# Setup of a graph kernel: the last adjacency block's scaling on Pool, its high part on VectorE

## The edit

The scaling of the last row block moves from VectorE to Pool, which does it after its two operations on d. VectorE still adds that block's diagonal, and then copies its high part; ScalarE no longer does. Two constant tiles of VectorE (`q_pow[0]`, `dt_i`) are written later, and the load of d is issued before those of the activation table and of w. TensorE's powers wait for the two semaphores in place of one.

```diff
+    LAST_ROW, S_COL = T - 1, 3
+    row_done, ph3_done = sem("row_done"), sem("ph3_done")
+
+    def row_block(t):
+        return (p_nat[:, t, :].rearrange("p (u q) -> p u q", u=T), a_nat[:, t, :].rearrange("p (q u) -> p u q", u=T))
...
         pool.wait_ge(d_done, 1)
         pool.tensor_scalar(d_dt[:, :], d_dt[:, :], DT, None, ALU.mult).then_inc(d_done, 1)
+
+        pool.wait_ge(adj_in[LAST_ROW], 16)
+        pool.wait_ge(col_done, S_COL)
+        dst, nat = row_block(LAST_ROW)
+        pool.tensor_scalar(dst, nat, s_col[:, LAST_ROW:T], None, ALU.mult).then_inc(row_done, 1)
...
     def scalar(act):
         act.dma_start(alpha_sb[:, :], alpha.rearrange("(p t) -> p t", t=T)).then_inc(alpha_in, 16)
+        act.dma_start(d_sb[:, :], d.rearrange("(p o) -> p o", o=1)).then_inc(d_in, 16)
...
         act.dma_start(w_sb[:, :], w).then_inc(w_in, 16)
-        act.dma_start(d_sb[:, :], d.rearrange("(p o) -> p o", o=1)).then_inc(d_in, 16)
...
         high_row(2)
         q_copy(0)
-        high_row(3)
...
         def rows(t):
-            dve.wait_ge(adj_in[t], 16)
-            dst = p_nat[:, t, :].rearrange("p (u q) -> p u q", u=T)
-            nat = a_nat[:, t, :].rearrange("p (q u) -> p u q", u=T)
-            col(dve.tensor_scalar(dst, nat, s_col[:, t:t + 1], None, ALU.mult))
+            if t == LAST_ROW:
+                dve.wait_ge(row_done, 1)
+            else:
+                dve.wait_ge(adj_in[t], 16)
+                dst, nat = row_block(t)
+                col(dve.tensor_scalar(dst, nat, s_col[:, t:t + 1], None, ALU.mult))
...
         for t in range(T):
             rows(t)
-        dve.tensor_scalar(q_pow[:, 0, :], ident[:, :], 1.0, None, ALU.mult).then_inc(i_done, 1)
-        dve.tensor_scalar(dt_i[:, :], ident[:, :], DT, None, ALU.mult).then_inc(i_done, 1)
+        dve.wait_ge(p_done, T)
+        dve.tensor_copy(p_h[:, LAST_ROW, :], p_nat[:, LAST_ROW, :]).then_inc(ph3_done, 1)
...
-        dve.wait_ge(ph_done, T)
+        dve.wait_ge(ph3_done, 1)
         dve.tensor_tensor(p_l[:, T - 1, :], p_nat[:, T - 1, :], p_h[:, T - 1, :].bitcast(F32),
                           ALU.subtract).then_inc(pl3_done, 1)
+        dve.tensor_scalar(q_pow[:, 0, :], ident[:, :], 1.0, None, ALU.mult).then_inc(i_done, 1)
+        dve.tensor_scalar(dt_i[:, :], ident[:, :], DT, None, ALU.mult).then_inc(i_done, 1)
...
-            pe.wait_ge(ph_done, T)
+            pe.wait_ge(ph_done, LAST_ROW)
+            pe.wait_ge(ph3_done, 1)
```

## The computation

```python
h = relu(layernorm(x))                       # x: (16, 512, 128)
# graph ODE, 8 Euler steps
h = h @ fc_in_w.T + fc_in_b;  x0 = relu(layernorm(x))
alph  = sigmoid(alpha_train)[:, None]        # (512, 1)
w_eff = w * clip(d, 0, 1) @ w.T              # (128, 128)
for _ in range(8):
    ax = einsum('nm,bmd->bnd', adj, h)       # adj: (512, 512)
    h  = h + (alph * 0.5 * (ax - h) + h @ w_eff - h + x0) / 8
x = x + h
# masked attention, 4 heads of 32, mask adj == 0
h = relu(layernorm(x))
q, k, v = split(h @ W)
x = x + softmax(q @ k.T / sqrt(32) + mask) @ v
```

## Baseline

| what | value |
|---|---|
| time, median of 3 runs | 637.94 us (637.63 to 638.17) |
| the profiled execution's own time | 639.08 us |
| its span in the trace | 637.2 us |
| TensorE (PE) busy | 612.1 us, 96% |
| VectorE (DVE) busy | 455.7 us, 72% |
| ScalarE (ACT) busy | 411.8 us, 65% |
| GpSimd (POOL) busy | 128.0 us, 20% |
| mean granted TensorE clock, share of full speed | 0.994 |

### Its profile

The page is one execution under the profiler, slowest core; times in us unless marked ns, Lnnn a source line. Parts: engine busy times, 40 slices in busy tenths (PEclk is TensorE's granted clock), DMA queues, the critical chain, the costliest instruction groups (busy, mean ns, idle before and its releaser), DMA issues.

```text
span 637.2 us, 13008 instructions
## 1 busy us (share of the span) xinstructions
PE 612.1 (96%) x3755; PEld 475.8 (75%) x3755; DVE 455.7 (72%) x1303; ACT 411.8 (65%) x987; POOL 128.0 (20%) x122
## 2 busy tenths in 40 slices
PE   8999999999999999999999887999999999999997
PEld 6688997899878998788997666666666666666664
DVE  6766463555545456363343698999999999999995
ACT  6344332523446225461132789999999999999995
POOL 5331253023420134301134400011010000000000
PEclk9999999999999999999999997999999999999999
DMA  3010100301444003340127899888887888888821
GB/s 120 18 51 16 66 19 0 116 33 34 167 149 148 33 33 134 142 151 2 33 82 231 169 367 328 175 190 186 185 186 184 185 184 188 181 187 182 191 94 40
DMA packets 48804, 82.58 MB, mean 130 GB/s; under 512 B 5120, under 2 KB 13952, under 8 KB 48640
## 3 DMA queue, kind: packets, MB, share of 16 engines
q1 hardware_dynamic: 48336, 82.07, 47.8%
q10 hardware_dynamic: 432, 0.07, 0.1%
HBM read 52.76 MB, written 29.36 MB: 129 GB/s over the span
## 4 chain that ended last, share of the span: by engine, by line
PE 59%; ACT 29%; issue 8%; DVE 2%; DMA 1%; ACTq 0%; DVEq 0%
ACT v L1646 19%; ACT p_t L1632 9%; PE ps_v L108 6%; PE ps_v L110 6%; PE ps_v L109 6%; PE ps_u L108 5%; PE ps_u L110 5%; PE ps_u L109 5%; PE ps_z L1300 5%; PE ps_z L1305 4%; PE ps_z L1301 4%; PE ps_p L567 3%; PE ps_t L89 1%; PE ps_k L89 1%; PE ps_s L1680 1%
## 5 line engine op out<-in xcount | busy, mean ns | idle before, releaser
L1646 ACT ACTIVATE v<-v,low 128x512 f32<-128x512 f32 x256 | 184.6, 736 | 0.6 <-DVE low L1666 0.5
L1666 DVE CUSTOM_DVE_ANT_0 v<-ps_s,pL 128x512 f32<-128x512 f32 x256 | 167.3, 681 | 5.9 <-PE ps_s L1680 2.7
L89 PEld LDWEIGHTS ps_t<-ident,v_raw 128*128 128x128 f32 x1024 | 112.4, 141 | 45.8 <-ACT p_t L1632 10.6
L89 PE MATMUL ps_t<-ident,v_raw 128*128 128x128 f32 x1024 | 122.1, 243 | 14.6 <-ACT p_t L1632 11.6
L1680 PE MATMUL ps_s<-pL,pH 128*128 128x512 f32 x256 | 122.6, 480 | 2.4 <-DVE low L1666 1.1
L1694 DVE COPY p_t<-ps_t 128x512 f32<-128x512 f32 x128 | 87.8, 686 | 1.5 <-PE ps_t L89 1.5
L1632 ACT ACTIVATE p_t<-ps_t 128x512 f32<-128x512 f32 x128 | 76.9, 600 | 1.6 <-PE ps_t L89 1.5
L1680 PEld LDWEIGHTS ps_s<-pL,pH 128*128 128x128 f32 x256 | 48.2, 188 | 30.9 <-DVE low L1666 17.4
L1617 POOL TENSOR_TENSOR o_n<-o_n,x 128x512 f32<-128x512 f32 x15 | 19.4, 1291 | 253.0 <-DVE o_n L1705 253.0
L1133 DVE TENSOR_TENSOR ut<-ps_u,ut 128x512 fp32r<-128x512 f32 x44 | 30.4, 690 | 51.4 <-ACT ut L982 51.4
L108 PE MATMUL ps_v<-rH,ut 128*128 128x384 f32 x192 | 64.9, 338 | 0.0
(11 more groups left out here) (264 smaller groups left out, 1073.8 us busy)
## 6 DMA issues: line engine op xcount, KB each, us to landing
pH<-qk_dram SPq DMA_DIRECT2D x64, 256.0 KB, 6.8
pL<-qk_dram SPq DMA_DIRECT2D x64, 256.0 KB, 7.6
qk_dram<-qk SPq DMA_DIRECT2D x12, 512.0 KB, 3.3
x_ln<-in_x SPq DMA_DIRECT2D x16, 256.0 KB, 2.8
x_res<-in_x SPq DMA_DIRECT2D x16, 256.0 KB, 2.7
x_dram<-v SPq DMA_DIRECT2D x16, 256.0 KB, 3.1
v_sb<-v_dram SPq DMA_DIRECT2D x16, 256.0 KB, 9.3
x<-x_dram SPq DMA_DIRECT2D x16, 256.0 KB, 5.3
```

Of the source, the lines that this page charges most:

```text
L89: return pe.transpose(out.bitcast(F32R), raw, ident[:, :])
L1646: act.activation(s_ring[:, n % RING, :], s_ring[:, n % RING, :], ACT.Exp, bias=low[:, n:n + 1], scale=-1.0, accum_out=lsum[par][:, n:n + 1 ...
L1666: dve.tensor_tensor_reduce(s_ring[:, n % RING, :], ps_s[S_BANK[n]][:, :], mask[:, n // HEADS, :], -SCALE, 3.0e38, ALU.add, ALU.min, low[:, ...
```

## Expected

The first 15 us were taken as bound by four small steps across VectorE, TensorE and ScalarE, then TensorE without a gap, so the setup's saving arrives once: 637.94 - 0.45, about 637.5 us, range 636.9 to 638.3.

## On the chip

The edit hardly moved the run time (+0.33%).

The changed kernel takes 640.17 us (median of 6 runs, 639.42 to 641.4); the kernel before took 637.64 us beside it (637.55 to 638.17). The ratio is 1.0033 with a 95% interval of 1.0022 to 1.0043: slower, by 0.22 to 0.43%.

A forecast was written before the change was run, and what follows sets the result against it.

The forecast's parts named there:

- With d sent earlier: Setup, Pool: the last block's scaling was put at roughly 6.5 to 8 us, before VectorE's third block is done.
- The gain of 0.45 us: Setup: ScalarE copies the first turned block near 9.9 instead of 10.36 us; VectorE's four subtractions shift by the same 0.45 us.
- The sum: Whole kernel: 637.94 us less the 0.45 us saved in the setup, about 637.5 us.
- The other side that I named: Setup: d no earlier, Pool's scaling over 2 us, its low parts about 1 us late, 638.9 us; slower by over 0.2%: 0.06.

## Review

### Why the prediction was wrong

The main cause of the loss is the load of d, 128 values of 4 bytes, which the change put ahead of that of w in ScalarE's queue. Swapping these two loads alone in the kernel before made it 640.29 us against 638.09 (ratio 1.0029, interval 1.0017 to 1.0041), about as much as the whole change (640.17, ratio 1.0033). Putting d back behind w in the changed kernel alone gave 638.83 us (ratio 1.0017) and brought the start of the ODE stage, the stage behind the setup, from 42.92 back to 41.76 us, where the kernel before had 41.65. That is about half of the loss in time; Pool's slower scaling is the second cause, 638.99 against 638.03 us by itself.

- **"With d sent earlier" the scaling would run from 6.5 to 8 us: the step that failed.** I took an earlier issue for an earlier landing, and did not ask what the load would delay. d was issued at 1.18 instead of 1.66 us, and Pool got it at 6.87 instead of 6.79; over all profiles it got it at 6.53 to 7.11 us with d ahead of w and at 6.16 to 6.79 with d behind. The adjacency blocks, which come by another engine's queue, took up to 6.3 us to land instead of 5.2, and w took 6.0 instead of 4.3. In the half microsecond from 4.0 us the mean busy share of the DMA engines was 0.41 after and 1.03 before; it was 0.25 to 0.41 in all six profiles with d ahead of w, and 0.95 to 1.05 in the four others. The Trainium skill (DMA: Bandwidth & Descriptors, section Issuing engines are not separate DMA queues) says that loads from different issuing engines run on the same 16 DMA engines and interleave; the delay of the adjacency blocks behind a load from ScalarE agrees.
- **Where it hurts.** In the changed kernel Pool had to wait for the last block until 8.43 us, and then scaled it in 2.15 us, to 10.63; VectorE had finished the same scaling at 9.31 before. So TensorE turned the last block at 11.07 instead of 9.75 us, and the ODE stage began 1.27 us later. Moving w's turning out of the way in the changed kernel left it at 639.59 us, with the last block still turned only at 10.81: there the late block and Pool bind. With VectorE scaling and d still early, w binds instead, as its turning stands ahead of all others in TensorE's list: it came at 7.79 us, after a 2.08 us wait. That kernel took 639.83 us, and behind the wait the granted clock was 0.57 of full speed from 8 to 12 us, that is for most of it 1.2 in place of 2.4 GHz; the second block's four pieces took 1.06 us to turn instead of 0.66. With w's turning moved behind that of the second block, TensorE kept a granted clock of 1.00 there and the ODE stage began at 41.79 instead of 43.34 us. The two paths run side by side, so in the changed kernel undoing either victim alone gives little back.
- **Pool's scaling was undersized.** It should have ended within about 1.5 us; 2.15 to 2.25 us were measured in four profiles, three times VectorE's 0.70. I took the price from a subtraction (1.26 us for 512 columns), and the scaling, which reads with a stride, is not that operation; no run separates the stride from the operation. Alone, in the old load order, it cost 638.99 against 638.03 us (ratio 1.0014). There Pool was done at 9.33 us, and what TensorE waited for, 1.10 us, was the third block, since VectorE's scaling of it went from 0.70 to 1.54 us beside Pool. The Trainium skill (GPSIMD Engine Reference, section Engine selection) calls Pool's one-input elementwise work roughly line-rate; here it took three times VectorE's time, and the measurement decides.
- **The gain of 0.45 us did not come.** The sum had it from ScalarE, which no longer copies the last block's high part and was to start on the turned blocks at about 9.9 us. With the early load and Pool's scaling both undone, so that VectorE's copy and the late constants were left, the ODE stage began at 41.64 us, before at 41.65, and the time differed by a ratio of 1.0008 (0.9999 to 1.0018). ScalarE came only 0.21 us earlier, since it then waited for TensorE to turn the last block, and VectorE's low part of that block, which the sum leaves out, took 1.20 instead of 0.77 us beside Pool's and made TensorE wait 0.35 us. The Trainium skill (GPSIMD Engine Reference, section Key points) says that Pool shares its SBUF interfaces with VectorE and that instructions with two SBUF inputs contend; the subtraction agrees: 0.68 us when Pool's own were over, or all but over, 1.19 to 1.20 beside them.
- **The other side that I named** (d lands no earlier, Pool takes over 2 us, the block comes at about 10 us, 638.9 us) was the right direction. It held d's landing for unchanged at worst, not that d would hold up the rest. I gave slower by over 0.2% a chance of 0.06.
- **What was right:** TensorE is full from 16 to 42 us after the change, 26.00 of 26.00 us, and what the setup loses arrives once: 1.27 us at the start of the ODE stage are 1.23 us at the first exponential of the attention stage.

Open: why a load of 0.5 KB holds the DMA engines up for so long, since the traces show the dip but not what the engines waited for, and no run changed the form of that load; and why the medians differ by 2.5 us where the two traces differ by 1.27 at the end of the setup. The profiled execution of before lay 1.4 us over its median. Most of what the profiles differ by behind the setup lies in the first 30 us of the attention stage, and no run was made on it.

### What to carry to other kernels

A load of a few bytes per partition need not be free because it is small: before it is moved ahead of a larger one, look at what lands behind it, in other queues too, and at the landing times rather than the issue times. An operation given to an idle engine is priced by that same operation in that access pattern, and the engine it leaves may slow down while the two work side by side. Where two paths end close to each other, undoing the cause of one shows only the difference to the other.

### What the runs showed of the hardware

- d issued 0.48 us earlier landed no earlier, and its neighbours later: in all profiles with d ahead of w the median adjacency block took 5.3 to 5.9 us to land and w 5.7 to 6.2; in those with d behind w 4.1 to 4.4 and 4.1 to 4.3.
- Pool scaled 128x512 values with a strided read in 2.15 to 2.25 us, and VectorE's same operation beside it went from 0.70 to 1.54 or 1.55 us.
- After TensorE had stood idle for 2.08 to 2.62 us for w, three profiles show a granted clock of 0.57 to 0.61 from 8 to 12 us; in the changed kernel, after 1.85 us of idleness, it was 1.00.
